# Mamba's layer norm in the scan: VectorE's part of a chunk one piece of side work later

### What does this kernel compute?

```python
def _layernorm(x, axis=-1, eps=1e-5):
    m = jnp.mean(x, axis=axis, keepdims=True)
    v = jnp.var(x, axis=axis, keepdims=True)
    return (x - m) / jnp.sqrt(v + eps)

def _L0_attn_a_ref(x, ...):                 # D_MODEL 1024, D_INNER 2048, D_STATE 16
    xb, zb = jnp.split(x @ in_proj_w, 2, axis=-1)
    xb = jax.nn.silu(conv(xb, conv_w) + conv_b)
    zb = jax.nn.silu(zb)
    ...
    decay = jnp.exp(dt[..., None] * A)
    inp = dt[..., None] * Bm[:, :, None, :] * xb[..., None]
    # h = decay * h + inp over time; y = sum over states of h * C
    y = y + xb * D
    return y * zb @ out_proj_w

x = x + _L0_attn_a_ref(_layernorm(x, axis=-1), ...)
x = x + _L0_ffn_ref(_layernorm(x, axis=-1), ...)
x = x + _L0_attn_b_ref(_layernorm(x, axis=-1), ...)
x = x + _L0_ffn_ref(_layernorm(x, axis=-1), ...)
```

### Which lines change?

At a chunk of quarters 1 to 3 the bank is no longer given back at once. The plan keeps the chunk in `copied`; when the next piece of side work comes, it first puts a new piece "nx" ahead of it, and then gives the bank back. "nx" is VectorE's alone: its two operations on the chunk are called there and no longer at "ap". ScalarE's copy stays at "ap". No operation is added or removed, and the first quarter and the norms after Mamba (`normalize_x1`) stay as they were.

```diff
@@ -315,6 +315,7 @@
         self.silus, self.adds = [], []
         self.slot = 0
         self.bt_at = {}
+        self.copied = None
@@ -422,6 +423,10 @@
     def work(self, it):
         kind = it[0]
+        if self.copied:
+            self.now.append(("nx", *self.copied[1:]))
+            self.drop(self.copied)
+            self.copied = None
         if kind == "st":
@@ -437,7 +442,7 @@
             if 0 < it[1] < NQ:
                 self.take(it)
                 self.free("xs", self.xs[it])
-                self.drop(it)
+                self.copied = it
             self.now.append(it)
@@ -1408,9 +1413,9 @@
             if kind == "st" and it[2] == 7:
                 variance(it[1])
-            elif kind == "ap" and it[1] < NQ:
+            elif kind == "nx" or kind == "ap" and it[1] == 0:
                 normalize(*it[1:])
-            elif kind == "ap":
+            elif kind == "ap" and it[1] >= NQ:
                 normalize_x1(*it[1:])
```

### What does the profiler show before the change?

One profiled execution on the slowest core, in us unless ns is written; L12 is line 12 of the kernel. 1 busy time (PEld: TensorE's weight loads), 2 busy tenths in 40 slices (PEclk: granted clock), 3 DMA queues, 4 the chain that ended last, 5 costly groups with the idle time before them and its releaser, 6 DMA issues.

```text
span 2868.3 us, 47945 instructions; the slowest of 8 cores (2842.1 to 2868.3 us)
## 1 busy us (share of the span) xinstructions
PE 2357.0 (82%) x16098; PEld 1128.2 (39%) x16340; DVE 1837.1 (64%) x1900; ACT 1786.0 (62%) x2520; POOL 1408.5 (49%) x737
## 2 busy tenths in 40 slices
PE   6657887688866888676666999999878887999999
PEld 2223332233322333232222444444656653444444
DVE  3479997899979999899996554330467673300000
ACT  3467996688866888677871753753343435744643
POOL 2368998699986999888882100200280144100000
PEclk8878998899988999898888999999999998999999
DMA  7644534553344444341116676233101112222234
GB/s 198 154 109 91 110 77 113 127 124 88 70 110 127 119 106 92 91 120 45 60 39 196 201 235 198 71 115 90 45 9 46 28 50 81 73 78 77 74 96 146
DMA packets 131582, 292.35 MB, mean 102 GB/s; under 512 B 16944, under 2 KB 25584, under 8 KB 129152
## 3 DMA queue, kind: packets, MB, share of 16 engines
q1 hardware_dynamic: 127168, 254.37, 29.9%
q0 software_dynamic: 4176, 34.90, 7.6%
HBM read 295.74 MB, written 57.90 MB: 123 GB/s over the span
## 4 chain that ended last, share of the span: by engine, by line
PE 53%; DVE 15%; ACT 13%; issue 11%; DMA 5%; POOL 1%; SPq 0%; DVEq 0%; ACTq 0%; another core or an unknown queue 0%; POOLq 0%
PE ps L2065 15%; PE ps L2048 15%; DVE X L1531 11%; ACT AR L1381 8%; PE ps L2131 5%; PE ps L1108 4%; PE ps L1219 3%; PE ps L2210 2%; DMA AR<-ip_bf 2%; PE ps L1195 2%; ACT L1381 2%; ACT L1365 1%; PE ps L1162 1%; POOL AR L993 1%; PE ps L1122 1%
## 5 line engine op out<-in xcount | busy, mean ns | idle before, releaser
L1531 DVE TENSOR_TENSOR_SCAN X<-AR,ps 128x512 bf16<-128x512 f32 x1024 | 1201.1, 1245 | 79.5 <-PE ps L1195 53.9
L993 POOL TENSOR_TENSOR AR<-X 128x2048 bf16<-128x2048 bf16 x256 | 1040.4, 4064 | 48.4 <-DVE X L1531 48.4
L1381 ACT ACTIVATE AR<-AR 128x512 f32<-128x512 f32 x1024 | 652.3, 711 | 34.8 <-DVE X L1531 34.0
L1195 PE MATMUL ps<-AR 64*128 64x128 bf16 x4096 | 218.0, 230 | 286.9 <-DVE X L1531 271.2
L2048 PE MATMUL ps<-AR 128*128 128x512 bf16 x2008 | 444.0, 379 | 3.9 <-DVE X L1518 1.3
L2065 PE MATMUL ps<-AR 128*128 128x512 bf16 x2007 | 440.4, 379 | 2.1
L2010 DVE TENSOR_TENSOR X<-AR,X 128x512 f32<-128x512 f32 x64 | 43.5, 692 | 471.9 <-ACT AR L1950 471.9
L1910 ACT ACTIVATE AR<-AR 128x1024 bf16<-128x1024 bf16 x256 | 258.4, 1047 | 128.3 <-DMA AR<-w1c 73.5
L1108 PE MATMUL ps<-X,AR 128*128 128x512 bf16 x1001 | 270.5, 415 | 54.0 <-DMA AR<-ip_bf 23.5
L1195 PEld LDWEIGHTS ps<-AR 64*128 64x128 bf16 x4096 | 131.7, 99 | 459.7 <-issue 458.8
L1219 PE MATMUL ps<-AR 128*128 128x512 bf16 x961 | 291.4, 426 | 18.3 <-issue 10.2
(11 more groups left out here) (143 smaller groups left out, 2452.2 us busy)
## 6 DMA issues: line engine op xcount, KB each, us to landing
AR<-w1c SPq DMA_DIRECT2D x128, 256.0 KB, 2.7
AR<-w SPq DMA_DIRECT2D x64, 512.0 KB, 4.7
AR<-w2c SPq DMA_DIRECT2D x128, 256.0 KB, 3.4
AR<-ip_bf SPq DMA_DIRECT2D x112, 256.0 KB, 4.1
AR<-x_fm SPq DMA_DIRECT2D x80, 256.0 KB, 5.5
AR<-op_bf SPq DMA_DIRECT2D x32, 512.0 KB, 5.6
AR<-cdg SPq DMA_DIRECT2D x48, 256.0 KB, 3.3
X<-ip_pk SPq DMA_DIRECT2D x16, 512.0 KB, 5.9
```

What stands on the lines that cost most here:

```text
L993: gp.e.tensor_tensor(out=flat(C.hc[J % 2]).rearrange("p (k e) -> p k e", k=2), in0=C.hh[J % 4], in1=C.cbc[q % 2][:, 2 * j:2 * j + 2, :], o ...
L1195: f = pe.e.matmul(C.bank(2 * (P % 2) + h)[:, tb * 128:tb * 128 + 128], C.vT[s % 2][64 * h:64 * h + 64, tb * 128:tb * 128 + 128], C.dg[q % ...
L1381: act.e.activation(out=C.dec[P % 4][:, n, :], in_=C.dtt[s % 2], func=AF.Exp, scale=C.av[:, c, 2 * p + n:2 * p + n + 1]).then_inc(S["act_ex ...
L1531: f = ve.e.tensor_tensor_scan(out=C.hh[J % 4][:, P % 2, n * TQ:(n + 1) * TQ], data0=C.dec[P % 4][:, n, :], data1=b[:, :, n], initial=0.0 i ...
```

### What were the times without the change?

| | before |
|---|---|
| time, median of 3 runs | 3024.07 us (2872.25 to 3110.18) |
| time of the profiled execution | 2869.88 us |
| its span, slowest core (core 4) | 2868.3 us |
| spans of the 8 cores | 2842.1 to 2868.3 us |
| mean granted TensorE clock of a core | 0.927 to 0.934 |
| VectorE busy over the span | 1837.1 us (64%) |
| TensorE matmuls busy | 2357.0 us (82%) |
| ScalarE busy | 1786.0 us (62%) |
| GpSimd busy | 1408.5 us (49%) |

### Did it help?

New time over old: 0.9925, so faster.

| | before | after |
|---|---|---|
| time, median of 5 runs | 2872.31 us | 2850.94 us |
| ratio, 95% interval | | 0.9925 [0.9903, 0.9946] |
| time of the profiled execution | 2869.88 us | 2851.8 us |
| its span, slowest core | 2868.3 us (core 4) | 2850.2 us (core 7) |
| VectorE busy | 1837.1 us | 1836.6 us |

The kernel is 0.75% faster, some 21 us. (Some executions of either kernel take up to 3111 us, with one die at a lower clock; the ratio leaves them out.)

The account below looks back on a forecast made before the run. VectorE's scans were taken to set the pace. Of 18.8 us of waits before the subtraction some 10 were kept, taking the profiled 2869.88 us to 2860 us, range 2838 to 3040; like for like, 18 us less to 15 us more.

Parts of the forecast that it names:

- Where it acts: In the scan, where VectorE is busiest: its 1024 scans take 1201.1 us, with 79.5 us idle before them; their pace sets later stages.
- How much is removed: VectorE's wait for ScalarE's copy before the subtraction at 24 norm chunks: 13 waits, at most 18.8 us removed.
- What comes back: Before the following scan, which also needs ScalarE's late decays, part of the wait returns; some 10 of 18.8 us kept.
- The held bank: PSUM bank kept until the next piece: costs little, order nearly the same; only step-size and transpose banks see one fewer.
- The way to the other side: TensorE or ScalarE waits 5.84 us for the bank at each of 24 chunks: 140 us more, 3010 us; over 2% slower 0.03.

### Why was the prediction right in direction and too small in size?

The measured outcome is 21 us less (0.9925 [0.9903, 0.9946]), and the lead at the end of the scan 20.0 us. The forecast was 10 us less, and 18 us less at best for like compared with like, so the gain came out twice as large; that the time lies inside the stated range is the doing of a range that was made wide for the spread of one kernel's executions.

The main cause is idle time of VectorE that work now fills: it no longer stops before ScalarE's copy of a chunk but runs the next scans first. A second cause is the place of the chunk's two operations, one piece later. Nearly all of the gain arises in the three stretches of the scan in which the chunks lie (mean of 8 cores): 257.1 us before, 238.0 after. With the change in place but the wait for the copy put back uncovered they take 250.0 us, and the kernel 0.998 [0.9958, 1.0001] of its time; with the wait put back but the earlier chunk's two operations left ahead of it, 245.2. So 12.0 of the 19.1 us come of covering the wait, and 7.1 are there with the wait in full.

- **Where it acts.** The prediction said that VectorE sets the pace in the scan and that what it saves there reaches the end. That held: the lead made at each group of chunks was still there 1000 us later, and with quarter 1's chunks alone moved it was 8.1 us after those chunks and 8.5 us at the end of the scan.
- **How much is removed.** It took the idle time before the subtraction, 18.8 us on the slowest core and 17.2 as the mean of 8, as the most that could be gained. Of that wait 11.9 us went (17.2 to 5.3), but another 7.4 us of idle time in front of scans went too (5.1 us less for TensorE, 2.9 less for ScalarE, 0.7 more for GpSimd), 19.3 in all. The bound failed by leaving out what the new place of the two operations is worth.
- **What comes back.** It expected that part of the wait returns before the next scan, because ScalarE owes that scan its decays, and so kept 10 of 18.8 us. This is the step that failed most: nothing came back, and the idle time in front of scans fell by those 7.4 us. It falls with the wait for the copy put back in full, too: in the three stretches VectorE's waits before scans for TensorE and ScalarE are 17.1 us before, 10.9 after the change, and 8.3 with the change and the wait uncovered. So it goes with the order of the work on VectorE and not with the covering; by what path is not shown. The chain of waits before the change, for quarter 1's fifth chunk (start, length, what), shows the engines in single file:

```profile
196.99 3.43 PE ps L1108 x8
...
200.49 0.62 ACT L1335
...
201.78 0.60 ACT AR L1335
...
202.40 1.28 ACT L1365
...
204.39 1.28 ACT L1381
...
206.32 0.70 ACT AR L1381
207.02 0.49 ACT ps L1308
...
207.61 0.71 DVE ps L1444
```

TensorE's projection, ScalarE's SiLU of the gate's projection (L1335), its step size (L1365), its decays (L1381; with a table load of 1.28 us ahead of each of the three) and at last the copy: VectorE stood 4.29 us at the end of this line, and its scans are what TensorE and ScalarE wait for in their turn. The decays that the next scan needed had been made before all this; only the copy was late, so that the prediction's reason for a part coming back, a ScalarE late with what the next scan needs too, did not hold here. After the change the same stretch is carried by scans first:

```profile
196.13 0.29 DVE X L1536
...
197.18 3.43 DVE X L1536 x3
...
200.65 0.11 issue
200.76 0.71 ACT AR L1386
201.47 0.48 ACT ps L1313
```

- **What TensorE does meanwhile.** Its wait for the scans from 165 to 235 us, before and after (total us, times, longest):

```profile
PE ps L1195 <- DVE X L1531: 34.4, 12, 9.2
PE ps L1200 <- DVE X L1536: 28.0, 16, 5.2
```

  Before, it waited up to 9.2 us for a scan there; its large projection stood at 196.99, and VectorE's next scans waited for TensorE (1.81 us at 200.99). After the change no scan of the slowest core waits for TensorE from 155 to 245 us. But the waits of the one don't explain those of the other: with the wait for the copy put back uncovered, TensorE waits 33.5 us from 165 to 240 us, up to 7.8 us, and in the first of the three stretches VectorE's scans still wait for it only 0.3 us, for 3.1 before. The granted clock rose as well: from 150 to 240 us it was 0.72 to 0.75 of 2.4 GHz by core before and 0.75 to 0.79 after, so part of the stretch ran at the lower level, 1.2 GHz, and a smaller part of it now. How much of the 5.1 us that the scans no longer wait for TensorE comes from earlier starts and how much from the clock was not separated.
- **The held bank.** The prediction gave it a small cost, a bank fewer for the step-size and transpose pieces. The cost is small, but by another way: in both kernels each of the 400 pieces that take a bank gets the same one, from the same last holder. In the scan, TensorE's projection waits five times on the 8 cores together for VectorE's late multiplication to give the bank back, 0.65 to 0.84 us each, half a microsecond a core; before the change it never does.
- **The way to the other side.** TensorE or ScalarE would stop for 5.84 us at the bank of each chunk, 140 us. Of that only the half microsecond a core just told is in the trace; ScalarE's wait before its copies for other than a load is 1.0 us in all. Between a chunk and the next taker of its bank two pieces take other banks, in every case, so VectorE was nearly always back in time.
- **The two waits that are left**, 5.3 us as the mean of the 8 cores, stand before the first and the fifth chunk of quarter 1 (3.63 and 1.45 us on the slowest core). The first lasts about as long as the root of the variance, which ScalarE makes right before the copy: with the copy moved ahead of the decays VectorE waited 5.79 us there, until the root. The second is the wait at the end of the chain above, 4.29 us before: the scans that now come first cover it in part.

The Trainium skill, "PSUM — Partial Sum Buffer", section "Engine vs sequencer instructions", says that the queues of ScalarE, VectorE and GpSimd are strictly first in, first out. This trace agrees: the scans behind the first chunk were held by its subtraction for 5.84 us, and with the order changed they ran in one piece with those ahead of them, 4.54 us from 168.00 on, with no wait for their data.

### What carries over to other kernels?

On an engine that sets the pace, put what depends on a slower neighbour one piece of work behind the request, with ready work between; it costs little if the buffer is not wanted before (here half a microsecond a core). Don't take the idle time before the waiting instruction as the bound of the gain: what the new order does to the waits behind it counts too (here 11.9 us less at the wait and 7.4 us less before the scans), and it need not come from the wait being covered. An experiment that puts a wait back must look at what now stands ahead of it, or it tests less than it claims. And a gain of a few microseconds is read between two marks around the place where it arises: counted from the start of the span, the run with the wait uncovered seemed to keep 3.0 of 20.0 us; between the marks it kept 7.1 of 19.1.

### What did the runs show of the hardware?

VectorE's tensor_tensor on 128x512 takes 0.69 us when one input lies in PSUM, at most 0.70 in 24 subtractions beside a busy GpSimd. With both inputs in SBUF it took 1.66 us in the mean and up to 4.50 us on the slowest core, next to GpSimd's product of 4.04 us on SBUF tiles, which kept its own length; where no instruction of GpSimd ran beside it, it took at most 0.69 us from SBUF too. A ScalarE copy of 0.58 us to PSUM is thus cheap: without the 24 copies the kernel took 1.2% longer.

The Trainium skill, "SBUF — State Buffer", section "Summary: rules for kernel authors", says that where a VectorE instruction has two SBUF inputs while the GpSimd one reads SBUF, the second to issue is blocked until the first finishes. The trace agrees: the multiplication that started 0.09 us after GpSimd's product at 219.22 ended 0.55 us behind it.
